# The order of two kinds of additions on GpSimd in a graph network layer

## The edit

In every step, the additions of A for three steps ahead now come before the sums of U for the next product; so far they came after.

```diff
             for t in range(STEPS):
+                if t + 3 < STEPS:
+                    add_left(t + 3)
                 if t + 1 < STEPS:
                     for k in prepared_at(t + 1):
                         add_right(k)
-                if t + 3 < STEPS:
-                    add_left(t + 3)
                 for k, (at, _, _) in enumerate(X_PLAN):
                     if at == t:
                         add_x(k)
```

## What the kernel has to compute

```python
h = maximum(layernorm(x), 0)              # x: 8 x 2048 x 128
y1 = adj @ h; y2 = adj @ y1; y3 = adj @ y2  # adj: 2048 x 2048, for each of the 8 batches
# the layer uses the same adj twice, so its 7 terms are 4 with summed weights
out = x + einsum('bnik,iok->bno', [h, y1, y2, y3, y1, y2, y3], weight)
```

## Baseline

| what | value |
|---|---|
| time, median of 2 runs | 1074.03 us (1072.48 to 1075.58) |
| profiled execution: time, span | 1078.76 us, 1077.0 us |
| TensorE matmuls, busy | 991.3 us (92%) |
| VectorE, ScalarE, GpSimd, busy | 788.3, 629.2, 611.5 us |
| additions of A on GpSimd (L500) | 58 of 2400 ns |
| two-block sums of U on GpSimd (L524, both from `u_blocks`) | 180 of 1381 ns |
| granted clock of TensorE | 0.962 of full |

### Its profile

How to read it: one execution, slowest core, us unless ns; L and a number is a source line. 1 busy time by engine, 2 the same in 40 slices (tenths; PEclk the granted TensorE clock), 3 DMA queues, 4 the chain that set the end, 5 groups by cost and what they waited for, 6 DMA issues and landing times.

```text
span 1077.0 us, 13511 instructions
## 1 busy us (share of the span) xinstructions
PE 991.3 (92%) x4296; PEld 811.3 (75%) x4296; DVE 788.3 (73%) x1300; ACT 629.2 (58%) x1070; POOL 611.5 (57%) x417
## 2 busy tenths in 40 slices
PE   9999776996987888974999999999999999999998
PEld 7888564875875667853888888888888888888887
DVE  6888455674775577844868778787988787887786
ACT  6999534745663656833555555555555555555552
POOL 3344457667685977846243532866678646327450
PEclk9999987997999999986999999999999999999999
DMA  6998766576476656757422224344585332232534
GB/s 183 245 264 225 231 222 234 192 245 243 174 247 247 238 220 243 292 199 282 162 98 98 98 98 147 128 167 147 212 291 170 129 118 97 91 135 95 175 132 157
DMA packets 63063, 198.48 MB, mean 184 GB/s; under 512 B 6544, under 2 KB 6544, under 8 KB 60944
## 3 DMA queue, kind: packets, MB, share of 16 engines
q1 hardware_dynamic: 53776, 172.45, 48.0%
q10 hardware_dynamic: 9216, 25.17, 5.9%
HBM read 155.65 MB, written 41.94 MB: 183 GB/s over the span
## 4 chain that ended last, share of the span: by engine, by line
PE 71%; DMA 12%; POOL 7%; DVE 4%; issue 3%; ACT 2%; POOLq 0%; ACTq 0%; DVEq 0%
PE ps_proj L605 21%; PE ps_proj L606 20%; PE ps_proj L607 20%; DMA a_raw<-panels 12%; POOL a_raw L500 5%; PE ps_proj L578 2%; PE ps_proj L580 2%; PE ps_proj L579 2%; DVE a_raw L768 2%; POOL r_sum L524 2%; PE ps_turn L561 1%; DVE a_lo L774 1%; ACT a_hi L665 1%; PE ps_proj L612 1%; DVE u_blocks L800 1%
## 5 line engine op out<-in xcount | busy, mean ns | idle before, releaser
L605 PE MATMUL ps_proj<-r_ring,a_hi 128*128 128x512 f32 x1248 | 499.7, 400 | 79.9 <-DVE a_lo L774 79.4
L606 PE MATMUL ps_proj<-r_ring,a_hi 128*128 128x512 f32 x1248 | 495.7, 397 | 0.0
L607 PE MATMUL ps_proj<-r_ring,a_lo 128*128 128x512 f32 x1248 | 494.8, 396 | 0.0
L800 DVE TENSOR_TENSOR u_blocks<-u_blocks,ps_proj 128x512 f32<-128x512 f32 x444 | 292.8, 684 | 120.1 <-PE ps_proj L607 119.6
L605 PEld LDWEIGHTS ps_proj<-r_ring,a_hi 128*128 128x128 f32 x1248 | 240.8, 193 | 139.9 <-DVE a_lo L774 87.5
L524 POOL TENSOR_TENSOR r_sum<-u_blocks 128x512 f32<-128x512 f32 x180 | 245.4, 1381 | 130.2 <-ACT r_ring L687 129.8
L665 ACT ACTIVATE a_hi<-a_raw 128x1024 fp32r<-128x1024 f32 x156 | 165.0, 1058 | 263.4 <-PE ps_proj L607 263.3
L607 PEld LDWEIGHTS ps_proj<-r_ring,a_lo 128*128 128x128 f32 x1248 | 240.3, 193 | 51.6
L606 PEld LDWEIGHTS ps_proj<-r_ring,a_hi 128*128 128x128 f32 x1248 | 241.0, 193 | 49.9
L500 POOL TENSOR_TENSOR a_raw<-a_raw 128x1024 f32<-128x1024 f32 x58 | 139.1, 2400 | 118.3 <-DMA a_raw<-panels 117.0
L780 DVE TENSOR_TENSOR r_ring<-ps_turn,r_ring 128x512 fp32r<-128x512 f32 x308 | 197.6, 683 | 6.7 <-ACT r_ring L687 6.7
(11 more groups left out here) (38 smaller groups left out, 523.6 us busy)
## 6 DMA issues: line engine op xcount, KB each, us to landing
a_raw<-panels SPq DMA_DIRECT2D x168, 512.0 KB, 4.1
a_raw<-a_sums SPq DMA_DIRECT2D x64, 512.0 KB, 3.3
y_spill<-a_raw SPq DMA_DIRECT2D x32, 512.0 KB, 4.3
a_sums<-a_raw ACTq DMA_DIRECT2D x32, 512.0 KB, 4.9
u_blocks<-y_spill SPq DMA_DIRECT2D x16, 1024.0 KB, 7.6
a_raw<-x_units SPq DMA_DIRECT2D x32, 256.0 KB, 3.7
out<-u_blocks ACTq DMA_DIRECT2D x32, 256.0 KB, 2.3
r_sum<-x_units SPq DMA_DIRECT2D x24, 256.0 KB, 4.4
```

What stands on the lines that cost most here:

```text
L605: nc.tensor.matmul(bank, hi, u_lo, start=j == 0 and not more, stop=False, skip_group_check=more)
L606: nc.tensor.matmul(bank, hi, u_hi, start=False, stop=False, skip_group_check=more)
L607: last = nc.tensor.matmul(bank, lo, u_hi, start=False, stop=j == QB - 1, skip_group_check=more)
L800: last = nc.vector.tensor_tensor(to, to, ps_hop[e % QB], ALU.add if into[b] > 0 else ALU.subtract)
```

## Forecast, written ahead of the run

The prediction took the loop as bound by TensorE, except in the first hop, where it has gaps. A gain of 8 to 12 us against 12 to 17 us lost gave about plus 5 us: 1079 us, range 1060 to 1100.

## On the chip

Change in run time: +2.2%.

The kernel after takes 1096.65 us (1096.54 to 1096.76) against 1074.03 us before: 1.0216 times as long, 95% interval 1.0181 to 1.0252. It is slower by some 22.6 us; the two profiled executions, 1096.76 us now, are 18.0 us apart.

The account below looks back on a forecast made before the run.

Parts of the forecast that it names:

- TensorE has gaps in the first hop only, and the change acts there: First hop: only there are tiles of A added up; TensorE busy 68.56 us in 80.00 and 77.97 in 100.00.
- Sums of U leave the chain, 8 to 12 us of gain: First hop's chain of loads and additions of A: sums of U hold 17.8 us; 8 to 12 us gained.
- TensorE waits some 8 us for rows 2 and 3 in a product's first step, and almost all of it moves the end: Product's first step: rows 2 and 3 of U, now behind A, ready about 267; new wait some 8 us.
- The pattern is clear at two products, 12 to 17 us lost, plus 5 us in all: First hop: the wait for rows 2 and 3 at two products loses 12 to 17 us; sum about plus 5.
- 1079 us, within 2%, range 1060 to 1100: Whole kernel: 1079 us, no change by 2% (chance 0.72), range 1060 to 1100 us.
- The other side: Rival: the wait for rows 2 and 3 comes at five products, 40 us less 10 gained, 1104 us; chance 0.19.

## Looking back

### Why the prediction was right on the side and wrong on the size

**The main cause.** In the first of the three hops (multiplications by adj) GpSimd adds tiles of A (adj) and sums U (the running value) for the next product, rows 0 and 1 of U for a product's first step of A and rows 2 and 3 for its second; ScalarE and VectorE split these sums for TensorE. GpSimd's order was changed, but ScalarE and VectorE kept theirs, in which two rows of U are split ahead of the A that GpSimd now adds first. So finished A waits on ScalarE (and its last addition on VectorE) for sums of U that come after it: at one product ScalarE took up A 3.5 us after it was added, against 0.04 us before, as it stood idle until a sum of U came and split U first, and TensorE's step on that A started later. Over the run ScalarE waited 172.7 us for sums of A and U together in place of 151.3, and 90.8 of them for U in place of 8.6. With half of the change alone (rows 0 and 1 of U behind A) the kernel took 1.0138 times as long as before; with the splits of these rows moved behind A's on ScalarE and VectorE as well, 1.0054 times. So for this half the cause is shown. With VectorE's last additions of A put ahead of the split of U, the whole change cost 1.04% in place of 2.16%. For rows 2 and 3 ScalarE's part was not tried by itself; that it is the same there is argued from the like order.

A sentence of the Trainium skill names the property: in "Perfetto Trace Analysis", section "Tensor Engine Instruction (MATMUL, LD_WEIGHTS)", ScalarE, VectorE and GpSimd are called strict FIFO. This case's trace agrees: at that product A was added by 257.17 us, and ScalarE, idle until 258.42, took up first the two splits of U, which stand ahead in its program, and A only at 260.70.

Step by step:

- *TensorE has gaps in the first hop only, and the change acts there.* Right. For the same 1359 matmuls from 110 us on TensorE was idle 93.2 us in place of 79.9 and 4.7 us longer busy at a lower granted clock (0.88 in place of 0.90); behind that both traces take 547 us for the same matmuls.
- *Sums of U leave the chain, 8 to 12 us of gain.* Not seen. The sums of U held 7.7% of the chain from 190 to 460 us in place of 6.6%, and issue (time in which an engine waited for nothing that the profile shows), of which a part was to go with them, 15.9% in place of 8.8%. GpSimd waited 144.6 us for loads of A in place of 117.0. With rows 0 and 1 alone behind A it waited 138.1 us, and 119.8 us once their splits were moved behind A's as well, so in this half the loads came late mostly because A was held up. TensorE's wait for A did fall by 10.8 us, but with it came 24.2 us of waits for U.
- *TensorE waits some 8 us for rows 2 and 3 in a product's first step, and almost all of it moves the end.* The wait is there: with these rows alone behind A, it was 7.66 us at one product. But TensorE had stood idle there for 2.37 us before its next step already, and over the run its waits for A fell from 79.4 to 54.5 us where 33.3 us of waits for U came, so much of the wait took the place of another. In the whole change the wait at that product was 1.98 us, and the step itself started 7.95 us later (264.00 in place of 256.05). The delay came where the prediction saw none.
- *The pattern is clear at two products, 12 to 17 us lost, plus 5 us in all.* This is the term that was mis-sized: the change as a whole lost 22.6 us net, with no gain of 8 to 12 us to be seen against it. The term counted rows 2 and 3 only and took the exchange of rows 0 and 1 for a gain. Measured alone, rows 2 and 3 cost 1.32% and rows 0 and 1, with no wait of TensorE for U in the hops, cost 1.38%. The prediction followed U only to TensorE and did not look at which engines take U and A in turn between GpSimd and TensorE.
- *1079 us, within 2%, range 1060 to 1100.* The time, 1096.65 us, lies in the range near its upper end; slower was right, the size was 22.6 us in place of 5, and the ratio of 1.0216 lies at the bound of 2%, which its interval (1.0181 to 1.0252) holds. The range was wide enough for a loss of which the prediction did not have the main cause; that is in part luck. The other side was stated as the same wait at five products, 1104 us; the size was near, but that wait was not its whole cause, since rows 0 and 1 alone cost some 14 us without it.

### What to carry to other kernels

Where several engines pass two streams of work on to one another, each in its own fixed order, the orders belong together: before one engine takes the second stream first, look up in which order the engines behind it take them, and exchange there as well or not at all. A wait is booked on what came last, so "waits for A" can mean that A was held up by U; the idle time of the engine between them, and what ended it, tells which. And what is held up holds its buffer: here GpSimd, put to A first, waited 144.6 us for loads of A in place of 117.0.

### What was not expected of the hardware

Putting VectorE's last additions of A ahead of its split of U, in the kernel before, turned the cause of TensorE's waits round and hardly moved the time: 57.0 us of waits for U and 27.7 for A in place of 79.4 for A, and the kernel took 1.0034 times as long. And TensorE ran slower behind some gaps. In the kernel after, TensorE was idle for 7.23 us up to 264.00; in the 2.8 us behind that the granted clock was 0.50 of full, the lower of its two levels (1.2 GHz), and matmuls started 0.43 us apart (264.59, 265.02, 265.45). From 400 to 406 us, without a gap, it was 1.00 (2.4 GHz), and they started 0.23 us apart (404.81, 405.04, 405.26). The kernel before has the same behind a gap of 2.73 us at that product (0.51 from 256.0 to 259.4). But the slow stretch need not start with the step: in the kernel before, a step that began at 404.77 behind 3.38 us of idle ran its first matmuls 0.23 us apart and slowed to 0.43 only from 406.29. Such stretches make part of the 4.7 us of longer busy time; how large a part was not worked out.
